# Swapping two instructions per step on ScalarE and on VectorE in a gated MLP pipeline

**Profiler page.** One profiled execution on the slowest core, in us unless ns is written; L12 is line 12 of the kernel. 1 busy time (PEld: TensorE's weight loads), 2 busy tenths in 40 slices (PEclk: granted clock), 3 DMA queues, 4 the chain that ended last, 5 costly groups with the idle time before them and its releaser, 6 DMA issues.

```text
span 70.9 us, 1096 instructions
## 1 busy us (share of the span) xinstructions
PE 64.7 (91%) x297; PEld 51.1 (72%) x297; DVE 47.6 (67%) x95; ACT 38.3 (54%) x75; POOL 25.0 (35%) x27
## 2 busy tenths in 40 slices
PE   5929999999999999999999999999999999995940
PEld 5829789878578888886777778777788788862730
DVE  0153533255599979789799797768858577958740
ACT  0715052387798796696566866443565534664200
POOL 4000298007655757696554493000700000000040
PEclk9999999999999999999999999999999999999999
DMA  0599999999997000000000000000000000000115
GB/s 0 110 325 331 286 295 307 271 305 212 307 325 245 23 0 0 5 0 0 0 5 0 0 0 0 0 0 9 0 0 0 0 0 0 0 0 0 54 46 195
DMA packets 8708, 6.48 MB, mean 91 GB/s; under 512 B 1408, under 2 KB 7168, under 8 KB 8704
## 3 DMA queue, kind: packets, MB, share of 16 engines
q1 hardware_dynamic: 8128, 6.23, 29.3%
q10 hardware_dynamic: 576, 0.21, 1.1%
HBM read 5.91 MB, written 0.52 MB: 91 GB/s over the span
## 4 chain that ended last, share of the span: by engine, by line
PE 65%; DVE 12%; ACT 8%; DMA 5%; issue 3%; POOL 2%; DVEq 0%; ACTq 0%; POOLq 0%
PE acc_ps L648 7%; PE up_ps L627 6%; PE up_ps L630 6%; PE gate_ps L627 6%; PE gate_ps L630 6%; PE acc_ps L640 6%; PE up_ps L624 6%; PE acc_ps L641 5%; PE gate_ps L624 5%; ACT h_hi L363 5%; DMA b_nat<-in_L_cond_Bs 5%; DVE up_ps L478 4%; DVE h_lo L494 3%; DVE up_ps L476 2%; POOL w_lo L277 2%
## 5 line engine op out<-in xcount | busy, mean ns | idle before, releaser
L277 POOL TENSOR_TENSOR w_lo<-w_raw,w_hi 128x512 fp32r<-128x512 f32 x15 | 19.4, 1293 | 19.4 <-ACT w_hi L337 12.6
L363 ACT ACTIVATE h_hi<-up_ps 128x512 fp32r<-128x512 f32 x23 | 13.8, 599 | 17.8 <-DVE up_ps L478 11.0
L494 DVE TENSOR_TENSOR h_lo<-up_ps,h_hi 128x512 fp32r<-128x512 f32 x23 | 15.9, 691 | 9.7 <-ACT h_hi L363 9.6
L372 ACT ACTIVATE gelu_g<-gate_ps 128x512 f32<-128x512 f32 x24 | 14.2, 593 | 1.6 <-PE gate_ps L627 1.6
L478 DVE SCALAR_TENSOR_TENSOR up_ps<-up_ps,route_w,gelu_g 128x512 f32<-128x512 f32 x15 | 11.3, 750 | 0.0
L640 PE MATMUL acc_ps<-h_hi,w_hi 128*128 128x512 f32 x24 | 10.0, 415 | 0.8 <-ACT h_hi L360 0.8
L648 PE MATMUL acc_ps<-h_lo,w_hi 128*128 128x512 f32 x24 | 10.3, 429 | 0.1
L627 PE MATMUL up_ps<-x_hi,w_lo 128*128 128x512 f32 x24 | 9.3, 395 | 0.2 <-POOL w_lo L277 0.2
L627 PE MATMUL gate_ps<-x_hi,w_lo 128*128 128x512 f32 x24 | 9.4, 392 | 0.0
L630 PE MATMUL gate_ps<-x_lo,w_hi 128*128 128x512 f32 x24 | 9.4, 392 | 0.0
L641 PE MATMUL acc_ps<-h_hi,w_lo 128*128 128x512 f32 x24 | 9.4, 392 | 0.0
(11 more groups left out here) (93 smaller groups left out, 77.3 us busy)
## 6 DMA issues: line engine op xcount, KB each, us to landing
w_raw<-in_L_cond_skill_gate SPq DMA_DIRECT2D x4, 256.0 KB, 3.4
w_raw<-in_L_cond_skill_up SPq DMA_DIRECT2D x4, 256.0 KB, 3.7
w_raw<-in_L_cond_skill_down SPq DMA_DIRECT2D x4, 256.0 KB, 4.2
gw<-in_L_cond_weight SPq DMA_DIRECT2D x2, 512.0 KB, 6.6
x_nat<-in_x SPq DMA_DIRECT2D x2, 256.0 KB, 4.1
out<-out_sb SPq DMA_DIRECT2D x3, 128.0 KB, 1.7
w_raw<-in_L_cond_shared_gate SPq DMA_DIRECT2D x1, 256.0 KB, 3.2
w_raw<-in_L_cond_shared_up SPq DMA_DIRECT2D x1, 256.0 KB, 4.2
```

The source lines that it names most:

```text
L277: nc.gpsimd.tensor_tensor(w_lo[:, ws, m], w_raw[:, ws, m], w_hi[:, ws, m].bitcast(F32), ALU.subtract).then_inc(w_lo_ready, 1)
L363: nc.scalar.activation(h_hi[:, s % H_SLOTS], up_ps[s % UPS][:], ACT.Copy).then_inc(h_hi_ready, 1)
L372: nc.scalar.activation(gelu_g[:, s % GELUS], gate_ps[s % GATES][:], ACT.Gelu_apprx_tanh) \
L494: nc.vector.tensor_tensor(h_lo[:, s % H_SLOTS], up_ps[s % UPS][:], h_hi[:, s % H_SLOTS].bitcast(F32), ALU.subtract).then_inc(h_lo_ready, 1)
```

**Old kernel.**

| what | value |
| --- | --- |
| time, median of 3 runs | 72.03 us (71.61 to 72.15) |
| time of the profiled execution, and its span | 72.73 us, 70.9 us |
| TensorE busy | 64.7 us (91%), 297 matmuls |
| VectorE busy | 47.6 us (67%) |
| ScalarE busy | 38.3 us (54%) |
| GpSimd busy | 25.0 us (35%) |
| ScalarE's waits for h ahead of `h_hi` (L363 on VectorE's L478 and L476) | 11.0 us and 5.7 us |
| VectorE's waits for `h_hi` ahead of `h_lo` (L494 on L363) | 9.6 us |
| TensorE's weight loads waiting for `h_lo` (L648 on L494) | 3.1 us in 12 waits |
| granted TensorE clock | 1.0 |

**Computes.**

```python
x = x + L0(x)                        # base weight plus LoRA, folded into one 128x128 weight per row
# second layer, for each row b: shared expert (k = 0) and two routed ones (k = 1, 2)
g = x @ gate_w                       # 128 -> 512
u = x @ up_w                         # 128 -> 512
acc += w_k * ((gelu(g) * u) @ down_w)   # 512 -> 128; w_0 = 1
x = x + acc
x = x + L2(x); x = x + L3(x)         # two 128x128 layers, folded into one weight and one bias
```

**Patch.** In the list of ScalarE, gelu of step s now stands ahead of `h_hi` of step s - 1. In the list of VectorE, h of step s now stands ahead of `h_lo` of step s - 1. Nothing else is changed: the instructions, their waits and the buffers are the same.

```diff
             for s in range(STEPS + 1):
-                if s >= 1:
-                    h_upper(s - 1)
                 if s < STEPS:
                     act.wait_ge(gate_ready, s + 1)
                     if s >= GELUS:
                         act.wait_ge(h_ready, s - GELUS + 1)
                     nc.scalar.activation(gelu_g[:, s % GELUS], gate_ps[s % GATES][:], ACT.Gelu_apprx_tanh) \
                         .then_inc(gelu_done, 1)
+                if s >= 1:
+                    h_upper(s - 1)
                 if s in SPLIT_AT:
                     w_split(*SPLIT_AT[s])
...
             for s in range(STEPS + 1):
                 if s in SUMS_AT:
                     group_sums(sum(n for t, n in SUMS_AT.items() if t < s), SUMS_AT[s])
+                if s < STEPS:
+                    h_product(s)
                 if s >= 1:
                     h_lower(s - 1)
-                if s < STEPS:
-                    h_product(s)
```

**Effect.** The edit saved 3.8% of the run time.

The changed kernel took 69.26 us in the median of six runs (68.81 to 69.71), against 71.95 us before: a ratio of 0.962, 95% interval 0.957 to 0.967. The profiled execution took 69.42 us with a span of 67.6 us. It was predicted at 69.4 us, in a range of 68.6 to 70.7.

A forecast was written before the change was run, and what follows sets the result against it. The prediction took a ring between VectorE and ScalarE, not TensorE, to set the pace in the kernel's second half. Gains of 1.15, 1.4 and 0.35 us less 0.3 made 2.6 us, so 69.4 us, range 68.6 to 70.7.

The forecast's parts named there:

- the mechanism of the prediction: Second half of the kernel: h ahead of h_lo fills VectorE's wait with 0.75 us of work, then TensorE sets the pace.
- Steps 9 to 23 at TensorE's pace: Steps 9 to 23: at 2.06 us a step, plus about 0.8 for extra matmuls, 1.15 of 30.80 us go.
- the fourth term: Steps 7 to 13: group sums and x1's lower part use up h_lo's spare 0.9 us; 0.3 us given back.
- The tail: Step 23's first gate matmul to last down matmul: without VectorE's lag, 5.24 us becomes about 3.85; 1.4 us go.
- The wait for the lower weights in step 4: Step 4: ScalarE comes about 1 us earlier to the weight split GpSimd waits for, freeing some 0.35 us.
- The strongest case against: Each step: h_lo behind the up product's wait stalls TensorE some 0.15 us, about 73 us in all; chance of slower 0.04.
- one ring: Second half: VectorE's h, ScalarE's h_hi, VectorE's h_lo, next h; 2.18 us a step against TensorE's about 2.06.

**Why the prediction held.**

The main cause of the 2.7 us is VectorE's order. In the kernel before, VectorE made h, waited 0.82 us for ScalarE's `h_hi`, made `h_lo`, and only then began the next h: 2.18 us a step (2.12 in the steps of the shared expert), while TensorE's nine matmuls need 2.04. With VectorE's half of the change alone (h ahead of `h_lo`, ScalarE's list as before) the kernel took 69.87 and 69.75 us in two sets of runs, against 71.92 before, and steps 9 to 23 with the tail took 33.67 us in place of 36.21. With ScalarE's half alone (gelu ahead of `h_hi`) it took 71.90 us. So the mechanism of the prediction was right for the main part of the gain; what it had wrong or left out stands in the terms below and behind them. The steps are the 24 steps of the gated MLP.

Term by term:

- **Steps 9 to 23 at TensorE's pace: predicted 1.15 us, measured about 1.2.** They fell from 30.97 to 30.02 us, and 0.2 of what was won is the loss of the fourth term; with VectorE's half alone, which does not have that loss, they took 29.75. That the size came out right is in part luck, by errors that cancel: the prediction took the start of step 9 from the chain of waits (29.95) and that of step 23 from the timeline (60.75), two views that stand 0.17 us apart; it took 2.06 us a step for 2.04, 0.28 us in 14 steps; and it counted 0.8 us for the extra matmuls of the last layers, which cost 1.15 (steps 19 and 21 take 2.29 and 2.94 us in the changed kernel).
- **The tail: predicted 1.4 us, measured 1.33.** From step 23's first gate matmul to the last down matmul it went from 5.24 to 3.91 us. That this is lag paid at the end was tested: with the new order in steps 20 to 23 alone, the tail took 3.92 us and the kernel 70.70 us, half of the gain for a sixth of the steps.
- **The wait for the lower weights in step 4: predicted 0.35 us, measured 0.47** (steps 2 to 5, 7.09 to 6.62 us). It comes from ScalarE's half, which by itself shortened this stretch to 6.66 us. Counted from step 2's first gate matmul, ScalarE came to the weight split in question 1.02 us earlier in the changed kernel, where the prediction said about 1 us, and the wait of the weight load, 0.62 us, is gone. But the prediction added it as if it stood alone, and it does not: with ScalarE's half alone, steps 5 to 23 grew by 0.45 us and the total stayed at 71.90. In this kernel the gain at the start was worth something only once the ring behind it was open.
- **Given back to the crowding on VectorE: predicted 0.3 us, measured 0.2.** Step 10 took 2.26 us where a plain step takes 2.04, and a weight load in it waited 0.38 us for `h_lo`. The size was nearly met, but not for the reason given, as told below the list.
- **The strongest case against, `h_lo` behind a wait for the up product stalls TensorE in each step: it did not come.** The weight loads waited for `h_lo` 0.9 us in 3 waits, before it was 3.1 us in 12.

The prediction laid the loss of the fourth term to VectorE's list, where two group sums and the lower part of x1 (the input of the gated MLP, here of the second row) stand ahead of h and `h_lo`. That is not enough: with VectorE's half alone the same passes stand there in the same order, and step 10 took 2.04 us. What differs is ScalarE, which has to make x1's upper part first. In the changed kernel it began this 0.33 us after step 9's first gate matmul, with VectorE's half alone 0.15 us before it, and in the changed kernel VectorE waited for it:

```profile
29.16 0.69 ACT L344 ACTIVATE x_hi<-acc_ps,bias 128x512 fp32r<-128x512 f32 x1
...
29.95 0.75 DVE L432 SCALAR_TENSOR_TENSOR x_lo<-acc_ps,bias,x_hi 128x512 fp32r<-128x512 f32 x1 [0.24 <-ACT x_hi L344]
```

The second profile of the changed kernel has the same 0.33 and 0.24 us, and 2.27 us for step 10. With ScalarE's new order in steps 1 to 3 alone, x1's upper part began 0.14 us before step 9, and step 10 took 2.05. So the loss belongs to ScalarE's half.

One thing the prediction left out. It spoke of one ring and laid its opening to VectorE's order, but `h_hi` stood ahead of gelu on ScalarE, which makes a second ring: h, `h_hi`, gelu, next h. With VectorE's half alone it could be read, 0.85 + 0.49 + 0.70 = 2.04 us, just TensorE's pace, and leaving it closed cost nothing from step 5 on. It cost at the start: in that kernel h of step 1 waited 1.22 us for its gelu, `h_lo` of step 0 stood behind it, TensorE idled 0.80 us, and steps 2 to 5 took 7.67 us, more than the 7.09 before the change. With ScalarE's new order in steps 1 to 3 alone they took 6.59 us, and from step 2 to the end 54.05 us, 0.2 less than with the whole change (54.27), as step 10's loss is not there. So ScalarE's half is worth nothing by itself. On top of VectorE's it is worth 0.8 us by the first pair of profiles (55.09 to 54.27) and 0.4 by the second (55.07 to 54.68), in which the changed kernel also waited 1.10 us for the weights of the last layers to land. The medians of the two pairs differ by 0.6 and 0.9 us.

The Trainium skill says, on the page "DVE: scalar operands, raw-bit mode, write accounting and state across instructions", in the section "Flops that outlive an instruction", that "the DVE's queue is one in-order queue". The trace of the kernel with VectorE's half alone agrees: `h_hi` of step 0 was ready at 13.11 us, and its `h_lo` began at 14.31, right behind the h that stood ahead of it.

**What to carry to other kernels.**

Where two engines hand one tile back and forth, follow the ring from a pass to the same pass of the next step and add it up; if it is longer than the step of the engine that should set the pace, put the next step's independent pass between the two halves of the hand-over. Look for every ring through the shared pass, because each order in a list closes another one, and a ring with no slack in the steady state can still cost in the first steps. A lag between engines is a stock: look for it at the end of the loop, and expect a gain ahead of a closed ring to be swallowed by it.

**What the runs showed of the hardware.**

The profiled executions of these kernels differ by up to 2.5 us ahead of step 2 of the gated MLP (11.62 to 14.08 us), though the code there is the same up to the first gelu and h: step 2's first gate matmul began at 13.80 us in the profile of the kernel before, at 13.33 in the changed one, and at 11.62 when that was profiled again. TensorE's first transposes of x show where most of this comes from. First the kernel before, then the changed kernel again, each a row of its timeline:

```profile
5.60 1.12 PE L561 MATMUL gate_ps<-ident,x_nat 128*128 128x128 f32 x4
```

```profile
5.37 0.66 PE L561 MATMUL gate_ps<-ident,x_nat 128*128 128x128 f32 x4
```

The same four transposes take 1.12 and 0.66 us. The four small matmuls behind them start 0.21 us apart in the one (6.51 to 7.36 us) and 0.11 us apart in the other (5.86 to 6.30), and the work goes on at such rates until both come to the same pace; in both traces TensorE had done the same 24 small matmuls before (0.78 to 3.5 us) and then idled until 4.8 us or later. The profile's granted clock reads 1.00 for this stretch in both (columns: stretch, length, TensorE busy with its matmuls, granted clock, DMA share, GB/s):

```profile
4.50:11.50 7.00, 6.55 (x28) 1.00 0.97 311
```

```profile
4.50:11.50 7.00, 6.45 (x38) 1.00 1.05 316
```

So the column shows no difference, and the starts do: 0.21 against 0.11 us is about the factor of two between the levels of the clock, 1.2 and 2.4 GHz. That it is the clock is argued from this factor and not shown by the column. The Trainium skill, page "TensorE: Matmul & The Clock Gate", section "Part 1: The HAM clock gate (the "warmup" mystery)", says that the number of slow matmuls at a kernel's start varies from run to run, which these traces agree with. The two profiled executions of the changed kernel came to step 2 1.71 us apart, so small differences are better read from a stretch that begins behind it. One execution of the kernel before took 104.81 us at a mean granted clock of 0.595; no trace of it was kept, and its cause stays open.
